# Gated cross-attention block: the product with the values in one burst per group of four slots

## The diff under test

`weigh` now takes the key block t as an argument, and the first slot of the group as s. It is called in one iteration of four, s = 4k+1, for all four key blocks one after another. Each of these is 4 matmuls, shown as 8 by the profile, so a burst has 32. In the other three iterations TensorE's order is the same without `weigh`. The last group, behind the loop, is done in one go in both kernels. The waits inside `weigh` and the orders of the other engines stay as they are.

```diff
-            def weigh(i, s):
+            def weigh(i, s, t):
 
-                (h, first), k, t, bank = head_and_batch(s - s % GROUP), GROUPS * i + s // GROUP, s % GROUP, 6 + s // GROUP % 2
+                (h, first), k, bank = head_and_batch(s), GROUPS * i + s // GROUP, 6 + s // GROUP % 2
                 if t == 0:
                     pe.wait_ge(v_window, 2 * i + h + 1)
                     pe.wait_ge(o_read, k + 1)
                 if t % 2 == 0:
                     pe.wait_ge(exp_done, 2 * GROUP * (k + 1) - 1 + t // 2)
                 for g in range(GROUP):
                     ins = nc.tensor.matmul(ps[VW * g:VW * (g + 1), bank, :], v_win[:, h, (first + g) * TT + t, :],
-                                           p_sb[:, (s - t + g) % (2 * GROUP), t, :],
+                                           p_sb[:, (s + g) % (2 * GROUP), t, :],
                                            start=(t == 0), stop=(t == TT - 1))
                 if t == TT - 1:
                     ins.then_inc(pv_done, 1)
...
                     if more:
                         scores(i, s + AHEAD_S, 0)
                         scores(i, s + AHEAD_S, 1)
-                    weigh(i, s)
+                    if s % GROUP == 1:
+                        for t in range(TT):
+                            weigh(i, s - 1, t)
                     if more:
                         scores(i, s + AHEAD_S, 2)
                     turn_scores(i, s + AHEAD_T, 0)
...
-            for s in range(SLOTS - GROUP, SLOTS):
-                weigh(TURNS - 1, s)
+            for t in range(TT):
+                weigh(TURNS - 1, SLOTS - GROUP, t)
```

## What the kernel has to compute

```python
q = split_heads(layernorm(x) @ Wq.T + bq)
k = split_heads(ctx @ Wk.T + bk)
v = split_heads(ctx @ Wv.T + bv)
scores = einsum('bhqd,bhkd->bhqk', q, k) / sqrt(16) + relative_bias      # bias: (1, 16, 512, 512)
attn = softmax(where(mask, scores, -inf), axis=-1)
out = einsum('bhqk,bhkd->bhqd', attn, v)
x = x + tanh(g_xattn) * (out @ Wo.T + bo)
x = x + tanh(g_ffn) * (gelu(layernorm(x) @ U1 @ V1 + b1) @ U2 @ V2 + b2)
```

## The kernel as it stood

| | before |
|---|---|
| median of 3 runs | 762.05 us (761.19 to 762.56) |
| profiled execution, own time | 762.26 us |
| its span in the profile | 760.5 us |
| PE busy over the span | 703.7 us (93%) |
| DVE / ACT / POOL busy over the span | 564.8 / 542.8 / 405.7 us |
| PE busy from 180 to 580 us | 399.9 of 400 us, granted clock 1.00 |
| ACT busy from 180 to 580 us | 338.9 of 400 us (85%) |
| DVE busy from 180 to 580 us | 316.7 of 400 us (79%) |
| one bias add on DVE, mean | 685 ns |

### One profiled run, no edit

The page is one execution under the profiler, slowest core; times in us unless marked ns, Lnnn a source line. Parts: engine busy times, 40 slices in busy tenths (PEclk is TensorE's granted clock), DMA queues, the critical chain, the costliest instruction groups (busy, mean ns, idle before and its releaser), DMA issues.

```text
span 760.5 us, 13620 instructions
## 1 busy us (share of the span) xinstructions
PE 703.7 (93%) x4750; PEld 459.9 (60%) x4750; DVE 564.8 (74%) x1427; ACT 542.8 (71%) x720; POOL 405.7 (53%) x380
## 2 busy tenths in 40 slices
PE   6799867799999999999999999999999937999996
PEld 5678755466666666666666666666666535666563
DVE  4999968578778877877777788778777546766662
ACT  2477767768888888888888888888888704544643
POOL 3556554456656655665665565666665335443440
PEclk8999998999999999999999999999999967999999
DMA  6566664652633624606416326246151032234301
GB/s 200 174 220 205 210 162 164 145 117 39 152 90 64 153 72 84 145 21 141 125 33 150 102 53 150 61 97 145 35 128 43 15 110 63 83 103 135 96 28 56
DMA packets 54610, 83.05 MB, mean 109 GB/s; under 512 B 8625, under 2 KB 38865, under 8 KB 51666
## 3 DMA queue, kind: packets, MB, share of 16 engines
q1 hardware_dynamic: 46866, 74.89, 38.0%
q10 hardware_dynamic: 7680, 7.34, 3.1%
HBM read 61.22 MB, written 20.97 MB: 108 GB/s over the span
## 4 chain that ended last, share of the span: by engine, by line
PE 72%; DVE 13%; DMA 5%; issue 3%; POOL 2%; ACT 2%; SPq 2%; DVEq 0%; ACTq 0%; POOLq 0%
PE ps L1023 28%; PE ps L978 16%; PE ps L1036 16%; PE ps L930 6%; DVE xn L709 3%; DVE stats L698 2%; DMA k_st<-qk_parts_dram 2%; DVE zf L727 2%; PE ps L1133 2%; DVE x_in L709 2%; PE ps L1091 2%; PE ps L1098 2%; PE ps L1081 1%; POOL rstd L424 1%; DMA qk_parts_dram<-parts 1%
## 5 line engine op out<-in xcount | busy, mean ns | idle before, releaser
L776 DVE CUSTOM_DVE_ANT_0 t_sb<-ps,bias_sb 128x512 f32<-128x512 f32 x512 | 335.1, 685 | 110.9 <-PE ps L978 110.4
L463 POOL TENSOR_TENSOR t_sb<-mx,t_sb 128x512 f32<-128x512 f32 x256 | 261.0, 1041 | 180.7 <-DVE mx L776 180.7
L625 ACT ACTIVATE p_sb<-ps 128x1024 f32<-128x1024 f32 x256 | 258.8, 1011 | 27.0 <-PE ps L1023 27.0
L1023 PE MATMUL ps<-ident,t_sb 128*128 128x128 f32 x2048 | 267.0, 273 | 0.8 <-ACT t_sb L594 0.6
L1023 PEld LDWEIGHTS ps<-ident,t_sb 128*128 128x128 f32 x2048 | 237.6, 141 | 22.3 <-issue 3.0
L594 ACT ACTIVATE t_sb<-t_sb,mx 128x512 f32<-128x512 f32 x256 | 180.0, 715 | 57.5 <-DVE mx L776 57.5
L978 PE MATMUL ps<-k_st,q_st 97*128 97x512 bf16 x512 | 176.2, 385 | 13.0 <-DMA k_st<-qk_parts_dram 9.3
L1036 PE MATMUL ps<-p_sb,v_win 128*32 128x512 f32 x1024 | 136.2, 606 | 0.6 <-ACT p_sb L625 0.6
L978 PEld LDWEIGHTS ps<-k_st,q_st 97*128 97x128 bf16 x512 | 49.4, 97 | 125.5 <-DVE mx L776 111.9
L678 ACT ACTIVATE hT<-ps,b_col 128x512 f32<-128x512 f32 x64 | 39.7, 692 | 24.0 <-PE ps L1091 24.0
L422 POOL TENSOR_TENSOR rstd<-mv,eps_pow 128x4 f32<-128x4 f32 x16 | 8.7, 545 | 83.5 <-DVE mv L703 83.5
(11 more groups left out here) (97 smaller groups left out, 810.0 us busy)
## 6 DMA issues: line engine op xcount, KB each, us to landing
bias_sb<-xattn_relative_bias_dram SPq DMA_DIRECT2D x16, 1024.0 KB, 6.3
qk_parts_dram<-parts SPq DMA_DIRECT2D x16, 768.0 KB, 4.3
q_st<-qk_parts_dram SPq DMA_DIRECT2D x15, 384.0 KB, 7.6
k_st<-qk_parts_dram SPq DMA_DIRECT2D x15, 384.0 KB, 9.9
x_in<-in_x_dram ACTq DMA_DIRECT2D x8, 512.0 KB, 5.9
values_dram<-o_sb SPq DMA_DIRECT2D x128, 32.0 KB, 1.7
n_in<-values_dram SPq DMA_DIRECT2D x8, 512.0 KB, 4.4
x<-in_x_dram SPq DMA_DIRECT2D x8, 512.0 KB, 5.4
```

The source lines that it names most:

```text
L463: ins = nc.gpsimd.tensor_tensor(t_sb[:, s % 2, t, :], mx[:, s % 2, t:t + 1].broadcast_to([P, S]), t_sb[:, s % 2, t, :], ALU.subtract)
L625: nc.scalar.activation(p_sb[:, s % (2 * GROUP), 2 * p:2 * p + 2, :], ps[:, 2 + 2 * p:4 + 2 * p, :], ACT.Exp, scale=-1.0).then_inc(exp_done, 1)
L776: nc.vector.tensor_tensor_reduce(out=t_sb[:, s % 2, t, :], in0=ps[:, t % 2, :], in1=bias_sb[:, u, t, :], scale=1.0, scalar=LOWEST, op0=ALU ...
L1023: ins = nc.tensor.transpose(ps[:, 2 + k, t * P:(t + 1) * P], t_sb[:, w, t, k * P:(k + 1) * P], ident[:, :])
```

## On the chip

The edit cost 8.3% of the run time.

| | before | after |
|---|---|---|
| median | 762.3 us | 825.31 us (824.54 to 826.34, 4 runs) |
| ratio to before, 95% interval | | 1.0829 (1.081 to 1.0848) |
| profiled execution: span | 760.5 us | 823.7 us |
| PE busy over the span | 703.7 us (93%) | 702.8 us (85%) |
| DVE / ACT / POOL busy | 564.8 / 542.8 / 405.7 us | 564.6 / 542.9 / 405.6 us |

The account below looks back on a forecast made before the run. The prediction took ScalarE, starved in each burst and pacing the other slots, as the bound: 13.8 + 2.8 = 16.6 us per group against 14.9 us, 31 x 1.7 = 53 us more, about 813 us; it forecast 812 us, range 788 to 833 us.

Parts of the forecast that it names:

- TensorE is gapless before, and no arithmetic is saved: Attention stage before: TensorE's pieces fill each 3.71 us slot, 14.9 us per group of four; the change removes no arithmetic.
- The burst: 3.6 to 4.0 us: Fourth slot of a group: the value product for all four key blocks holds TensorE for 3.6 to 4.0 us.
- 0.3 us saved at the edges: Scores behind a product take 0.32 us, others 0.22 us; three edges less save about 0.3 us per group.
- ScalarE is starved for 2.8 us in each burst: Fourth slot: ScalarE's queue empties at 3.45 us, its next tile comes at about 6.2 us, some 2.8 us idle per group.
- ScalarE sets the pace of the three other slots, at 3.45 us: Slots without a burst: TensorE needs only 2.7 us, ScalarE's two sign changes and two exponentials 3.45 us, so ScalarE paces.
- ScalarE has no slack: Over a group, ScalarE cannot win back the some 2.8 us it stands idle in the burst.
- 13.8 + 2.8 = 16.6 us: Group of four slots after: ScalarE's 13.8 us of work plus 2.8 us idle, 16.6 us against 14.9 us before.
- 31 x 1.7 = 53 us: Whole loop: 31 groups, each 1.7 us longer, add 53 us, to about 813 us.
- The other side, 753 us: Buffered tiles carry ScalarE through the burst, TensorE stays the bound: 9 us less, 753 us; faster by over 0.2% had 0.05.

## Afterwards

### Why the prediction was right in its time and wrong in what sets it

The main cause, as the runs show it: a slot without the value product takes 3.51 us, though TensorE has only 2.79 us to do in it. The third score tile of a slot goes into the PSUM bank of the first and waits for VectorE's bias add, 0.93 us from the end of one to the start of the other; TensorE makes the second score meanwhile and then stands idle for 0.72 us. The kernel before did 0.99 us of the product in that wait. The change takes it out of three slots, which get only 0.2 us shorter (3.72 to 3.51 us), and puts it into the fourth, which gets 2.7 us longer (3.72 to 6.44 us). That is 2.1 us per group of four; over the 29 groups between the second burst and the last the mean went from 14.91 to 17.06 us, 62.4 of the 63 us between 762.3 and 825.31 us.

- **The time.** Forecast 812 us, range 788 to 833 us, slower with a chance of 0.92. Measured 825.31 us. The mechanism given for it was another than the one measured, so that the time fell into the range is in good part luck.
- **TensorE is gapless before, and no arithmetic is saved.** Right. It was busy for 299.9 of 300 us, and its busy time over the kernel is the same to 1 us.
- **The burst: 3.6 to 4.0 us, with 0.3 us saved at the edges.** Nearly right: 3.57 us, against four times 0.99 us. The 0.3 us were those of the scores behind a burst; that the burst itself is 0.39 us shorter than four pieces was a term left out.
- **ScalarE is starved for 2.8 us in each burst.** Right as a fact, 2.81 us in the trace. But it is not what binds: in the slot with the burst, 6.44 us long, TensorE itself is at work for all but about 0.15 us, so that slot is long by TensorE's own work and not by ScalarE's idleness. With the burst cut in two, which by this reasoning leaves about 0.65 us of starvation twice, the kernel should have taken 768 us and took 803 us (one run).
- **ScalarE sets the pace of the three other slots, at 3.45 us.** This is the step that failed, and with it the claim that ScalarE has no slack. The 3.45 us was the sum of four records, two of 715 and two of 1012 ns, but these overlap by about 0.1 us each, and the four take 3.16 us; ScalarE waits 0.35 us in such a slot. The slot is 3.51 us long because of the bias add's round trip. With ScalarE's sign change cut from 0.72 to 0.40 us the slot stayed at 3.51 us and the kernel became 6 us faster, where by the prediction's reasoning it would have been 40 us. The wrong figure stood within 0.06 us of the right one, by chance, which is one reason why the total came out near.
- **The sum.** 13.8 + 2.8 = 16.6 us per group was forecast, 17.06 us is the mean measured, and 0.45 us x 29 groups is the 13 us between 812 and 825 us. Of it 0.2 us lie in the slots without a burst (three of 3.51 us, where the sum had 3.45 us) and 0.2 us in the fourth (6.44 us of TensorE, where the sum had 3.45 us and an idle stretch of 2.8 us, 6.25 us together). Besides, 31 x 1.7 = 53 us on top of 762 us is 815 us, not 813 us; the 31 bursts of the loop have 30 groups between them, and the first of these became only 0.2 us longer.
- **The other side, 753 us, buffered tiles carrying the engines through.** It did not come: a bank of scores more gained 7 us only (818.31 us).

What is shown: the round trip is open in three slots, 0.93 us long, and leaves TensorE idle for 0.72 us in each (the trace after). Work put back into it is nearly free: 83 us of matmuls whose result is thrown away, put into that place, cost 8 us (833.6 us). Without any burst, the product moved from that place to the end of the iteration made slots of 4.6 us out of 3.72 us, in three of four. What is shown as well is that the round trip is not alone. With a third PSUM bank for the scores it is gone from the chain, and the next loop, from TensorE through ScalarE's exponential and sign changes, with or without VectorE's bias adds, and back, holds the slots at 3.4 to 3.7 us. With the first transpose moved into the wait, and the second ahead of the fourth score, TensorE waited up to 1.27 us for ScalarE and the kernel was 23 us slower. So ScalarE is in the second loop, by the time in which a tile passes through it and not by being busy throughout, and "one wait costs 63 us" would be wrong: the slots hit a floor of about 3.5 us made of two loops of nearly one length, and the burst stands on top of it. The Trainium skill, on the page "Perfetto Trace Analysis", section "Optimization Strategy", says that a gap repeating on the engine that should be full can mean too few buffers in SBUF or PSUM. The trace agrees in that the gap was a bank's, and the run with one bank more shows how little that can be worth, 7 of 63 us. What was not tried is both loops taken away at once, more banks and a deeper store for the sign-changed tiles; so how far the slots could fall below 3.4 us stays open.

### What to carry to other kernels

On an engine that works without a gap, a piece of work can be two things, load and cover. Before moving it, look at what the other engines do while it runs and ask how long the first instruction behind it would have waited: here 0.72 us of a 0.99 us piece was cover, and removing the piece gained 0.2 us. An even spread of independent work between two dependent steps is worth keeping even if a burst has fewer edges, and the fill for a hole must be something whose own inputs are early. To tell whether an engine paces a stretch, take the distance between the starts of its instructions, not the sum of their records, and look for idle time ahead of them.

### What was not expected of the hardware

- Column-strip matmuls in one long burst cost 0.86 us per key block behind the first (3.57 us for four, 1.85 us for two, 0.99 us for one): an edge of about 0.13 us per burst. What the change could save at best is by an estimate 0.39 us per group in the product and 3 x 0.10 us in the scores behind it (0.32 against 0.22 us), 0.7 us together.
- ScalarE's sign change of 128 columns still took 0.40 us, against 0.72 us for 512: on a straight line through the two, an estimate, 0.29 us of it does not shrink with the columns.
- The idle stretches of 0.72 us in three slots of four did not lower TensorE's clock: the granted clock was 1.00, the 2.4 GHz level, from 180 to 660 us after the change, with TensorE busy for 34 to 36 us of every 40. With the product moved to the end of the iteration in the kernel before, TensorE was busy for 31 to 33 us of every 40, and there the clock did fall: in every third group, right after idle stretches of 1.43 and 0.22 us, it was at 0.50, the 1.2 GHz level, for some 3 us, and the slot took 7.5 us where it took 6.1 us in the other groups.
